# Regrouping the score and maximum passes of a layernorm, attention and mixture-of-experts kernel

**Trace summary.** One profiled execution on the slowest core, in us unless ns is written; L12 is line 12 of the kernel. 1 busy time (PEld: TensorE's weight loads), 2 busy tenths in 40 slices (PEclk: granted clock), 3 DMA queues, 4 the chain that ended last, 5 costly groups with the idle time before them and its releaser, 6 DMA issues.

```text
span 668.8 us, 23323 instructions
## 1 busy us (share of the span) xinstructions
PE 590.9 (88%) x9056; PEld 331.5 (50%) x9056; DVE 519.2 (78%) x1089; ACT 424.4 (63%) x546; POOL 392.9 (59%) x682
## 2 busy tenths in 40 slices
PE   1378899999999999999999999999999999989861
PEld 0235455464646555554646465555546464646321
DVE  4559767888898888888888988888888888787401
ACT  1212466767767676767677676777677776766760
POOL 5332464866676674848666766748486656643460
PEclk9759589999999999999999999999999999999895
DMA  2443323445454445445454545454454545441222
GB/s 77 115 130 84 106 57 107 135 124 163 118 150 126 140 133 148 119 125 148 117 142 147 149 124 152 122 149 119 127 147 111 154 140 135 121 127 39 69 81 67
DMA packets 90886, 80.94 MB, mean 121 GB/s; under 512 B 26511, under 2 KB 74127, under 8 KB 90767
## 3 DMA queue, kind: packets, MB, share of 16 engines
q1 hardware_dynamic: 81562, 66.35, 36.8%
q10 hardware_dynamic: 9216, 13.11, 5.6%
HBM read 52.96 MB, written 25.69 MB: 118 GB/s over the span
## 4 chain that ended last, share of the span: by engine, by line
PE 72%; DVE 14%; ACT 5%; issue 4%; DMA 2%; SPq 1%; POOL 1%; ACTq 0%; POOLq 0%
PE pv_ps L697 20%; PE ring_ps L643 10%; PE misc_ps L771 10%; PE misc_ps L715 7%; PE ring_ps L680 7%; DVE block_max L848 6%; PE misc_ps L717 4%; PE misc_ps L716 4%; DVE rope_b L887 3%; PE misc_ps L742 3%; PE misc_ps L790 3%; PE ring_ps L671 2%; ACT hT L553 2%; ACT probs L522 2%; PE misc_ps L800 1%
## 5 line engine op out<-in xcount | busy, mean ns | idle before, releaser
L848 DVE TENSOR_REDUCE block_max<-ring_ps 128x16 f32<-128x1024 f32 x288 | 348.7, 1214 | 48.9 <-PE ring_ps L680 48.7
L522 ACT ACTIVATE probs<-ring_ps 128x1024 f32<-128x1024 f32 x288 | 293.1, 1024 | 122.0 <-PE ring_ps L643 120.7
L447 POOL TENSOR_SCALAR_AFFINE_SELECT probs<-probs 64x256 f32<-64x256 f32 x512 | 203.4, 414 | 135.6 <-ACT probs L522 111.8
L697 PE MATMUL pv_ps<-probs,v_pad 128*32 128x512 f32 (+7 forms) x2048 | 159.4, 418 | 2.9 <-POOL probs L447 1.5
L643 PE MATMUL ring_ps<-q_stack,k_stack 51*64 51x512 bf16 (+7 forms) x2048 | 119.7, 299 | 3.1 <-ACT probs L522 2.2
L680 PE MATMUL ring_ps<-k_stack,q_stack 48*64 48x512 bf16 (+7 forms) x2048 | 116.0, 289 | 0.0
L697 PEld LDWEIGHTS pv_ps<-probs,v_pad 128*32 128x32 f32 x2048 | 50.5, 109 | 74.1 <-issue 56.9
L771 PE MATMUL misc_ps<-w_sb,hT 128*128 128x128 f32 x512 | 74.1, 288 | 2.7 <-ACT hT L553 2.7
L643 PEld LDWEIGHTS ring_ps<-q_stack,k_stack 51*64 51x64 bf16 x2048 | 40.0, 105 | 70.8 <-issue 57.0
L553 ACT ACTIVATE hT<-misc_ps,b_sb 128x512 f32<-128x512 f32 x64 | 44.0, 688 | 48.2 <-PE misc_ps L717 48.2
L455 POOL TENSOR_TENSOR rope_a<-rope_a,rope_b 128x512 f32<-128x512 f32 x31 | 39.6, 1278 | 58.7 <-DVE rope_b L887 58.7
(11 more groups left out here) (72 smaller groups left out, 635.9 us busy)
## 6 DMA issues: line engine op xcount, KB each, us to landing
w_sb<-in_L_ffn_W_dram SPq DMA_DIRECT2D x32, 256.0 KB, 2.9
pv_dram<-pv_sb ACTq DMA_DIRECT2D x32, 256.0 KB, 3.7
q_parts_dram<-parts SPq DMA_DIRECT2D x32, 192.0 KB, 3.1
k_parts_dram<-parts SPq DMA_DIRECT2D x32, 192.0 KB, 2.7
k_stack<-k_parts_dram SPq DMA_DIRECT2D x64, 96.0 KB
q_stack<-q_parts_dram SPq DMA_DIRECT2D x64, 96.0 KB
x_in<-in_L_attn_x_dram SPq DMA_DIRECT2D x16, 256.0 KB, 4.3
k_stack<-k_parts_dram SPq DMA_DIRECT2D x64, 64.0 KB
```

The source lines that it names most:

```text
L447: pool.affine_select(out=view, in_=view, compare_op=ALU.is_ge, fill=0.0, base=0, pattern=[[0, view.shape[1]], [1, KB]], channel_multiplier ...
L522: nc.scalar.activation(probs[:, k % 9, :], scores_buf(k)[:, :], ACT.Exp, scale=SCALE)\
L697: last = nc.tensor.matmul(pv_ps[32 * p:32 * p + 32, KB * j:S], v_pad[par][:, j, PH * half + p, :], probs[:, ch, col:col + S - KB * j], sta ...
L848: nc.vector.tensor_reduce(block_max[:, k // 9, k % 9, :], max_buf(k)[:, :].rearrange("q (a c) -> q a c", c=KB), AX.X, ALU.max).then_inc(bl ...
```

**Timings so far.**

| what | value |
|---|---|
| time, median of 3 (lowest to highest) | 666.16 us (663.98 to 666.82) |
| time of the profiled execution, its span | 670.81 us, 668.8 us |
| PE busy | 590.9 us, 88% |
| PEld busy | 331.5 us, 50% |
| DVE busy | 519.2 us, 78% |
| ACT busy | 424.4 us, 63% |
| POOL busy | 392.9 us, 59% |
| mean granted PE clock | 0.949 |
| chain that ended last | PE 72%, DVE 14%, ACT 5%, issue 4% |

**Reference program.**

```python
def _layernorm(x, axis=-1, eps=1e-05):
    m = jnp.mean(x, axis=axis, keepdims=True)
    v = jnp.var(x, axis=axis, keepdims=True)
    return (x - m) / jnp.sqrt(v + eps)
...
    q, k, v = jnp.split(x @ w_qkv, 3, axis=-1)     # to 16 heads of 8, then rope on q and k
    scores = jnp.einsum('bhqd,bhkd->bhqk', q, k) * scale
    scores = jnp.where(causal, scores, jnp.finfo(scores.dtype).min)
    attn = jax.nn.softmax(scores, axis=-1)
    out = jnp.einsum('bhqk,bhkd->bhqd', attn, v)
    return out.transpose(0, 2, 1, 3).reshape(B, S, D) @ w_out
...
    top1 = jnp.argmax(jnp.einsum('bh,he->be', x.mean(axis=1), Wr) + br, axis=-1)
    h = jax.nn.relu(jnp.einsum('bnh,bhf->bnf', x, W1[top1]) + b1[top1][:, None, :])
    return jnp.einsum('bnf,bfh->bnh', h, W2[top1]) + b2[top1][:, None, :]
...
xn = _layernorm(x)
x = x + attention(xn) + ffn(xn)
```

**Modification.** Each step now has 12 gaps in place of 18 slots. Three passes in turn (score, maximum, score, then maximum, score, maximum) stand together as a cluster, and the value sums and `misc` follow in the gap behind it; the ring's order is the same. The second feed-forward product, four pieces in four slots before, is one piece in gap 6. The first feed-forward product of a row is spread over two steps (gaps 8 and 11, then 1 and 3), and the three projections in slots 0 to 2 go to gaps 0, 2 and 4. The transposed maxima and the router's scores are written to the value sums' bank rather than the shared one. The normalising product moves from DVE to POOL, the statistics of the layernorm run one step earlier, and the k parts' loads have a semaphore apart from q's. Work of ACT, POOL and SP is put in the matching gaps. What follows is PE's and DVE's part, with the new tables.

```diff
-    GROUP_SLOT = {1: (0, 0), 3: (0, 1), 5: (0, 2), 7: (0, 3), 8: (0, 4),
-                  10: (1, 0), 12: (1, 1), 14: (1, 2), 16: (1, 3), 17: (1, 4)}
+    GAPS = 12
+    def cluster(c):
+        k = 3 * (c // 2)
+        return [("s", k), ("m", k), ("s", k + 1)] if c % 2 == 0 else [("m", k + 1), ("s", k + 2), ("m", k + 2)]
+    def chunks(kind, c):
+        return [k for what, k in cluster(c) if what == kind]
+    GROUP_GAP = {1: (0, 0), 2: (0, 1), 3: (0, 2), 4: (0, 3), 5: (0, 4),
+                 6: (1, 0), 8: (1, 1), 9: (1, 2), 10: (1, 3), 11: (1, 4)}
     GROUP_OPS = [1, 2, 2, 2, 1]
     N_MASK = 2 * 2 * sum(GROUP_OPS)
@@ -100,11 +112,11 @@
     PV_PARTS = [[0], [1, 7], [2, 6], [3, 5], [4]]
-    PV_SLOT = {5: (0, 0, 0), 6: (0, 0, 1), 7: (0, 0, 2), 12: (0, 0, 3), 13: (0, 0, 4),
-               14: (0, 1, 0), 15: (0, 1, 1), 17: (0, 1, 2), 0: (-1, 1, 3), 1: (-1, 1, 4)}
-    FFN_SLOTS = [4, 5, 6, 7]
-    FFN2_SLOTS = [8, 9, 10, 11]
+    PV_GAP = {3: (0, 0, 0), 4: (0, 0, 1), 5: (0, 0, 2), 6: (0, 0, 3), 7: (0, 0, 4),
+              9: (0, 1, 0), 10: (0, 1, 1), 11: (0, 1, 2), 0: (-1, 1, 3), 1: (-1, 1, 4)}
+    ROUTE = 96
...
+            def normalise(b):
+                pool.wait_ge(recip_spread, at(16, b, -1, 15))
+                pool.tensor_tensor(numer[:, :], numer[:, :], denom[:, :], ALU.mult).then_inc(attn_done, 1)
...
+                    if half == 0:
+                        pe.wait_ge(m_split, at(8, b, 0, 5))
+                    else:
+                        if later(v := at(8, b, 1, 1)):
+                            pe.wait_ge(m_split, v)
+                        if later(v := at(1, b, 3, 0)):
+                            pe.wait_ge(route_done, v)
                 pe.wait_ge(masked, at(N_MASK, b, off, masked_after(half, i) - 1))
...
                 pe.wait_ge(row_max_done, at(16, b, off, 8 * half + 7))
+                if later(v := at(2, b, off - 1, half)):
+                    pe.wait_ge(pv_copied, v)
                 for r in range(2):
-                    last = nc.tensor.matmul(misc_ps[32 * r:32 * r + 32, 0:KB],
+                    last = nc.tensor.matmul(pv_ps[32 * r:32 * r + 32, 0:KB],
                                             row_max[:, half, :, :].rearrange("q p i -> q (p i)"),
                                             ident[:, KB * r:KB * r + KB], start=True, stop=True)
...
+            def ffn2(b, par):
+                pe.wait_ge(relu_done, at(FC, b, 1, FC - 1))
+                for t in range(TT):
+                    for c in range(FC):
+                        last = nc.tensor.matmul(misc_ps[:, 128 * t:128 * t + 128],
+                                                hT[:, c, 128 * t:128 * t + 128], w2_sb[1 - par][:, c, :],
+                                                start=(c == 0), stop=(c == FC - 1))
+                last.then_inc(ffn2_done, 1)
...
+            def misc(b, par, c, has):
+                if c == 0 and has(2) and b != -2:
+                    pe.wait_ge(relu_done, at(FC, b, 1, 1))
+                    project(b, 2, par, 1)
+                if c == 1 and has(1):
+                    if has(2):
+                        pe.wait_ge(rope_done, at(4, b, 2, 1))
+                    else:
+                        pe.wait_ge(relu_done, at(FC, b, 1, 1))
+                    ffn1(b, 1, 1 - par, 2)
+                if c == 2 and has(0):
+                    transpose_max(b, 0, 1)
+                if c == 2 and has(2) and b != -2:
+                    pe.wait_ge(relu_done, at(FC, b, 1, 2))
+                    project(b, 2, par, 2)
+                if c == 3 and has(1):
+                    if has(2):
+                        pe.wait_ge(rope_done, at(4, b, 2, 2))
+                    else:
+                        pe.wait_ge(relu_done, at(FC, b, 1, 2))
+                    ffn1(b, 1, 1 - par, 3)
+                if c == 4 and has(2) and b != -2:
+                    pe.wait_ge(relu_done, at(FC, b, 1, 3))
+                    project(b, 2, par, 3)
+                if c == 5 and has(1):
+                    if has(2):
+                        pe.wait_ge(rope_done, at(4, b, 2, 3))
+                    else:
+                        pe.wait_ge(relu_done, at(FC, b, 1, 3))
+                    project_v(par)
+                if c == 6 and has(1):
+                    pe.wait_ge(v_done, at(2, b, 1, 1))
+                    ffn2(b, par)
+                if c == 7 and has(3):
+                    if has(1):
+                        pe.wait_ge(ffn_done, at(1, b, 1, 0))
+                    elif has(2):
+                        pe.wait_ge(xnT_done, at(1, b, 2, 0))
+                    transpose_x(b)
+                if c == 8:
+                    if has(1):
+                        transpose_max(b, 1, 0)
+                    if has(3):
+                        score_experts(b)
+                    if has(2):
+                        if has(3):
+                            pe.wait_ge(xnT_done, at(1, b, 3, 0))
+                        else:
+                            pe.wait_ge(ffn_done, at(1, b, 1, 0))
+                        ffn1(b, 2, par, 0)
+                if c == 9 and has(-1):
+                    if has(2):
+                        pe.wait_ge(relu_done, at(FC, b, 2, 0))
+                    elif has(1):
+                        pe.wait_ge(ffn_done, at(1, b, 1, 0))
+                    else:
+                        pe.wait_ge(out_done, at(1, b, -2, 0))
+                    project_out(b)
+                if c == 10 and has(3):
                     if b == -3:
                         pe.wait_ge(w_ready, 14)
                     elif has(-1):
                         pe.wait_ge(out_done, at(1, b, -1, 0))
                     else:
...
+                        pe.wait_ge(relu_done, at(FC, b, 2, 0))
+                    for i in range(4 if b == -3 else 1):
+                        project(b, 3, 1 - par, i)
+                if c == 11 and has(2):
+                    if has(3):
+                        pe.wait_ge(rope_done, at(4, b, 3, 0))
                     else:
...
             def step(b, par, has):
-                for k in range(SLOTS):
-                    if has(0):
-                        scores(b, par, k, has)
-                    if has(1):
-                        max_scores(b, par, k, has)
-                    if k in PV_SLOT and has(PV_SLOT[k][0]):
-                        off, half, i = PV_SLOT[k]
+                for c in range(GAPS):
+                    for what, k in cluster(c):
+                        if what == "s" and has(0):
+                            scores(b, par, k, has)
+                        if what == "m" and has(1):
+                            max_scores(b, par, k, has)
+                    if c in PV_GAP and has(PV_GAP[c][0]):
+                        off, half, i = PV_GAP[c]
                         pv(b, off, par if off == 0 else 1 - par, half, i)
-                    misc(b, par, k, has)
+                    misc(b, par, c, has)
             rows(pe, step)
...
             def step(b, par, has):
-                for k in range(SLOTS):
-                    if has(1):
-                        block_maxima(b, k)
-                    for off, i in projections(b, k):
-                        if has(off):
-                            rope(b, off, i)
...
-                                                resid[:, :, :], ALU.add).then_inc(out_done, 1)
+                for c in range(GAPS):
+                    for n, k in enumerate(chunks("m", c)):
+                        if has(1):
+                            block_maxima(b, k)
+                        if c == 5 and n == 0 and has(-1):
+                            reciprocals(b)
+                    if c == 0:
+                        if has(0):
+                            row_maxima(b, 0, 1)
+                        if has(2) and b != -2:
+                            rope(b, 2, 1)
+                    if c == 2:
+                        if has(0):
+                            split_max(b, 0, 1)
+                        if has(2) and b != -2:
+                            rope(b, 2, 2)
+                    if c == 4:
+                        if b == -3:
+                            ln_stats(b, 3)
+                        if has(3):
+                            ln_variances(b)
+                        if b == -2:
+                            first_k_parts()
+                        if has(2) and b != -2:
+                            rope(b, 2, 3)
+                    if c == 6:
+                        if has(1):
+                            row_maxima(b, 1, 0)
+                        if has(3):
+                            ln_apply(b)
+                        if b == -3:
+                            order_weights()
+                        if has(1):
+                            add_bias(b, par)
+                    if c == 8:
+                        if has(1):
+                            split_max(b, 1, 0)
+                        if has(3):
+                            router(b)
```

(178 more changed lines are left out.)

286 lines of the change are left out of this document (89 added, 197 removed).

**Outcome.** The edit cost 11.7% of the run time.

The changed kernel takes 743.95 us (median of 4, 740.19 to 746.72), the kernel before 665.91 us (median of 4). The ratio is 1.1173, with a 95% interval of 1.1111 to 1.1234: slower by 11.7%, where 645 us was forecast. The profiled execution took 745.8 us, its span is 744.0 us.

The account below looks back on a forecast made before the run. The prediction took PE to bound the steady part: six rounds fewer save 1.9 us a step, less 0.6 us of waits for DVE leaves 1.3 us, 21 us in all, so 666 - 21 = 645 us, range 629 to 665.

Parts of the forecast that it names:

- the prediction's sum: Whole kernel: 1.9 us a step saved on PE, less 0.6 us of DVE waits, 21 us in all off 666.
- PE bounds the steady part: Steady steps of 36.83 us: PE is the limit, busy 38.29 of 40 us with the full clock granted.
- DVE has little slack: Steady steps: DVE is busy 34.95 of 40 us, 32.2 us of a step, little slack at a 35 us step.
- the strongest way to slower: Every other cluster: PE behind DVE's second maximum, 0.5 us in each of six pairs; 38 us a step, about 685 us.
- a round between the passes and the other work: PE going from score and maximum passes into a gap and back: some 0.32 us a round.
- six rounds fewer: PE's step with 12 rounds instead of 18: saves 1.9 us a step, some 31 us over 16 steps.
- the way back to the passes: PE returning from a gap: some 0.12 us, a score pass taking 0.34 where the maximum pass takes 0.22.
- the way into other work: PE going into a gap: some 0.20 us, from a split product's first matmul against its second of the same size.
- The 0.43 us: Chain time of a split product's first matmul on PE, where the second of the same size takes 0.23 us.
- DVE's waits: PE's waits for DVE in a step, put at 0.6 us, with two block maxima in turn in half the clusters.
- 1.3 us would be left: Saving a step after 0.6 us of waits for DVE is taken off 1.9 us; 21 us in all.

**Why the prediction was wrong.**

The main cause of the loss is one operation that the change put late on POOL, an engine with time to spare. The change makes the third part of q on POOL in gap 6, behind the work on k. SP, which sends its transfers in program order, stood idle for 6.7 us until that part was there; then q's write, q's loads, k's write, k's loads and, last, the row maxima's rows took 19.4 us where 15.3 were left in the step, and PE waited about 4 us at the head of each step (4.16 in the step followed here), with the granted clock at 0.60 for the next 4.25 us. Nothing in the prediction's sum stands for this: it put the transfers at nothing. With that one operation moved to the head of the gap before and nothing else changed, the time fell from 743.95 to 672.66 us, which is 71 of the 78 us. With the third parts made late in the kernel before, which has no clusters, the time rose from 667.97 to 785.94 us. With the row maxima's loads put first in the queue and the late part left, the time was 756.13 us, no better, as another transfer of the late queue then made the wait.

- That PE bounds the steady part and DVE has little slack: right for the kernel before. The step that failed is that the sum had only PE and DVE in it. The prediction listed what moves on the engines and never followed the transfers between the steps: what SP's queue holds from k's third part to the first score pass, in which order, and how much time was left over. The trace of the kernel before has q's and k's writes start at 313.32 and 317.50 us and the last of the maxima's loads issued by 331.05 and landed some 1.2 us later, against a score pass at 334.20: some 2 us to spare for the whole chain, which could be read before.
- That the strongest way to slower is PE behind DVE's second maximum in a cluster: not what made the kernel slower, so the chance of 0.15 for slower rested on the wrong reason. The wait is there, with 1.37 us a step once q's third part is early, but not much larger than the 1.08 us a step of waits for the shared bank that the change took away.
- That a round between the passes and the other work costs 0.32 us, and six rounds fewer save 1.9 us a step: the saving is real, the size too large. With the block maxima halved in both kernels, so that the ring holds PE up less, PE was busy 35.5 us a step before and 34.2 with the clusters: 1.3 us. Its parts can be read where nothing stops PE. A cluster takes 0.84 to 0.90 us, so 12 take some 10.44, where 18 pairs of 0.62 us took 11.16, which is 0.7 us, or 0.12 us for the way back to the passes, six times as forecast. The second feed-forward product takes 3.77 us, where four pieces of 1.09 took 4.36, which is 0.6 us. So the way into other work, 0.20 us, was counted six times but saved only three times, where pieces of that product now follow one another. The 0.43 us from which the 0.20 was read stands behind a value product in the same slot and not behind a pass, and ten value products a step with other work behind them stand in both kernels. The Trainium skill, "TensorEngine Tiling (Array Packing)", section "Key Properties", says that a change of the tiling mode drains the engine; the runs fit this, with (4.36 - 3.77) / 3 = 0.2 us for each entry that the feed-forward product is spared, but no run shows that the drain is what these 0.2 us are.
- That DVE's waits cost 0.6 us a step of this and 1.3 us would be left: wrong also without the late transfer. With q's third part early the step is 36.93 us, against 36.83 before, and the kernel is still 0.7% slower (672.66 us; the interval is 0.46 to 0.95%). The saving went into waits that the new order makes: 1.37 us for block maxima, where 0.6 was put, and 0.60 for the normalising product, which had cost PE nothing in a steady step while it was on DVE. With the block maxima halved in both kernels, the clusters took 655.01 us against 657.48, which the noise covers; with the normalising product back on DVE too, 649.54 us, which is just clear of it; of PE's 1.3 us a steady step, 0.35 came through (35.82 against 36.17). How much would be left with full maxima and every other wait mended was not tried, nor was the early part with the normalising product on DVE at full maxima.

**What to carry to other kernels.**

Before a reordering is priced by the busiest engines, follow each chain that crosses from one pass of the loop to the next, transfers and all, and note how many microseconds it has to spare: here some 2 us to spare decided over 78. An in-order transfer queue is an engine like the others, and its idle time before a late operand counts, whatever share of the span it is busy. And a wait that bears an engine's name may begin two operations earlier, at a transfer; moving one operation, and making the same delay in the old order, settled what the wait's name left open.

**What the runs showed of the hardware.**

DVE's layernorm product on 128x128 elements in SBUF took 344 ns (median) in the kernel before and 918 ns after, where POOL's operations on q's and k's parts run at the same time (in one step four of DVE's products took 3.39 us, from 306.81 to 310.18, while POOL was busy from 306.48 on). With only q's third part moved away on POOL the median was 340 ns again. The three rows are the kernel before, the changed one, and that with q's third part early:

```profile
L946 DVE TENSOR_SCALAR x_in<-x_in,mean_var,rstd x64: 333/344/1283, 6.3 to 535.3; 128x128 f32<-128x128 f32 x64
```

```profile
L1025 DVE TENSOR_SCALAR x_in<-x_in,mean_var,rstd x64: 334/918/1300, 6.4 to 600.6; 128x128 f32<-128x128 f32 x64
```

```profile
L1026 DVE TENSOR_SCALAR x_in<-x_in,mean_var,rstd x64: 333/340/1192, 6.3 to 538.6; 128x128 f32<-128x128 f32 x64
```

The Trainium skill, "SBUF — State Buffer", section "SBUF: two separate sides", says that VectorE and GpSimd share a pair of ports, and that a GpSimd instruction, or a VectorE instruction of a kind that needs the pair, holds it to its end while the other blocks; the medians fit this. It cost PE little here, because the second feed-forward product ran until 310.07 beside it, and DVE's next operation, on that product's result, started at 310.18.

The other surprise is the price of a short stop: 4.16 us of idleness were followed by 4.25 us at a granted clock of 0.60, in which a group of 16 matmuls of the value sums that takes 1.07 us elsewhere (from 305.30 in the same trace) took 1.93:

```profile
329.25 1.93 PE L742 MATMUL pv_ps<-probs,v_pad 128*32 128x320 f32 x16
```
